# First and last batches of an attention and expert kernel: other carriers for Z and R, another order of work, and the last batch by token tiles

### Which function is being tuned?

```python
x = L0_attn_hidden_states                      # 16 batches x 256 tokens x 128
# attention on layernorm(x): 16 heads of 8
attn = jnp.einsum('bhld,bhrd->bhlr', q, k) * scale
dist = jnp.clip(dist, -64, 8) + 64             # distance of key and query
rel = jnp.einsum('bhld,lrd->bhlr', q, dist_emb[dist]) * scale
attn = jax.nn.softmax(attn + rel, axis=-1)
out = jnp.einsum('bhlr,bhrd->bhld', attn, v)
x = x + out.transpose(0, 2, 1, 3).reshape(B, L, H) @ Wo.T + bo
# experts on layernorm(x): each token goes to one of 8 experts
logits = x @ gate_w.T
sel, rw = argmax(logits), sigmoid(max(logits))
for e in range(8):
    xs = x * (rw * (sel == e))[:, None]
    out = out + (xs @ w_up[e].T) * silu(xs @ w_gate[e].T) @ w_down[e].T
x = x + out
```

### What was edited?

At the start, Z of batch 0 is filled by four DMAs, after ScalarE has cleared it. Seven R blocks are written by VectorE with a masked copy straight from the bank; the other nine are copied whole by ScalarE into RTMP, and GpSimd writes them to R times the block mask. R is no longer cleared. The biases' load goes ahead of the second selection matrix and has a semaphore of its own. The table of distances is made after four R blocks. The first two steps and the last two are written out in an order of their own.

In the steps between, the queries of batch i+2 follow score chunk 8 (before: chunk 10), down, the turn of x2 and the logits come up to a chunk earlier, the second norm goes ahead of the experts' masks, and maximum 14 is taken in the step before.

In the end, the last batch's scores go to four banks, its outputs and experts to banks of their own, its expert stages by token tiles (128 tokens); VectorE makes its 16-bit splits in place of GpSimd. 66 of the warm-ups at the end are left out and none of those at the start. XM is masked by token tiles in every batch.

```diff
 WARM_UPS = {
     ("x_turn", 0): 17, ("project_qk", 0): 2, ("queries", 0): 4, ("max_chunk", 1): 5,
-    ("h_turn", 14): 12, ("x2_turn", 15): 10, ("down", 14): 2, ("logits", 15): 2,
-    ("experts", 15): 3, ("gate_up", 15): 17, ("h_turn", 15): 17, ("down", 15): 13,
+    ("x2_turn", 15): 3, ("logits", 15): 2, ("experts", 15): 2, ("gate_up", 15): 3,
 }
+        def score_bank(bt, n):
+            return (SC[0], SC[1], MX[0], MX[1])[n % 4] if ends(bt) else SC[n % 2]
+            def load_r(bt):
...
+                for a in range(4):
+                    sp.dma_start(R[bt.par][32 * a:32 * a + 32, :, :, :, :]...
-            sp.wait_ge(s_zero, 1)
-            sp.wait_ge(s_qd, x1.count(2, 2))
-            for j in range(4):
-                sp.dma_start(Z[1][32 * j:32 * j + 32, j, :, :],
-                             QD[32 * j:32 * j + 32, :, :]).then_inc(s_z[1], 16)
+            for bt in (x0, x1):
+                sp.wait_ge((s_qzero, s_zero)[bt.b], 1)
+                sp.wait_ge(s_qd, bt.count(2, 2))
+                for j in range(4):
+                    sp.dma_start(Z[bt.b][32 * j:32 * j + 32, j, :, :],
+                                 QD[32 * j:32 * j + 32, :, :]).then_inc(s_z[bt.b], 16)
             load_m(x0)
             write_queries(x2)
+            load_m(x1)
+            load_r(x2)
...
 # ScalarE
-            def relative_block(bt, half, j):
-                act.wait_ge(s_rzero, 2)
-                act.wait_ge(s_rsel_full, R_ORDER[bt.b, half, j])
-                for a in range(4):
-                    rows = slice(QR * a, QR * a + QR)
-                    last = copy(R[bt.par][rows, j, :, QR * half:QR * half + QR, a],
-                                r_bank(bt, half, j)[rows, :].rearrange(...)[:, :, :, a], ACT.Copy)
+            def relative_block(k):
+                b, half, j = R_SHIFTED[k]
+                act.wait_ge(s_rsel_full, R_SELECTED[b, half, j])
+                copy(RTMP[:, 512 * k:512 * k + 512], r_bank(Batch(0, b), half, j)[:, :], ACT.Copy)
 # GpSimd
+            def relative_block(k):
+                b, half, j = R_SHIFTED[k]
+                pool.wait_ge(s_rtmp, k + 1)
+                g.tensor_tensor(R[b][:, j, :, QR * half:QR * half + QR, :], RTMP[...], BLOCK..., ALU.mult)
 # VectorE
-            def stack_first():
-                dve.wait_ge(s_qd, 2)
-                for j in range(4):
-                    v.tensor_scalar(Z[0][:, j, :, :]..., QD[:, :, :]..., BLOCK[:, j:j + 1], None, ALU.mult)
 # TensorE, the step
                 score_chunk(i0, 8)
-                score_chunk(i0, 9)
-                max_chunk(i1, 10)
-                score_chunk(i0, 10)
                 queries(i2, 0)
                 queries(i2, 1)
+                max_chunk(i1, 10)
+                score_chunk(i0, 9)
+                score_chunk(i0, 10)
                 max_chunk(i1, 11)
+                down(m2)
                 score_chunk(i0, 11)
+                x2_turn(m1)
                 score_chunk(i0, 12)
-                down(m2)
                 max_chunk(i1, 12)
-                x2_turn(m1)
                 max_chunk(i1, 13)
+                logits(m1)
                 score_chunk(i0, 13)
-                logits(m1)
                 max_chunk(i1, 14)
 # TensorE, what now follows batch 0's last score chunk
+            keys(x2, 1)
+            pv(x0, 0)
+            keys(x2, 0)
+            keys_far(x2)
+            pv(x0, 1)
+            values(x2)
+            score_chunk(x1, 0)
+            score_chunk(x1, 1)
+            max_chunk(x2, 0)
...
 # TensorE, the end (xd, xp, xl: batches 13, 14, 15)
+            pv(xl, 0)
+            pv(xl, 1)
+            gate_up(xp, 0)
+            down(xd)
+            project_out(xl)
+            gate_up(xp, 1)
+            x2_turn(xl)
+            logits(xl)
+            h_turn(xp)
+            experts(xl)
+            down(xp)
+            gate_up(xl, 0)
+            gate_up(xl, 1)
+            for t in range(NT):
+                h_turn_last(t)
+            for t in range(NT):
+                down_last(t)
```

More of the change, by code:

```diff
@@ L286, in run, with ends, pv_bank, wo_bank @@
         def run(eng, step_all):
-            for i in range(1, NB + 2):
+            for i in range(2, NB - 1):
                 step_all(i // 2, i % 2)
-        x0, x1, x2 = [Batch(0, k) for k in range(3)]
+        xd, xp, xl = [Batch(0, NB - k) for k in (3, 2, 1)]
+        def ends(bt):
+            return bt.b == NB - 1
+        def score_bank(bt, n):
+            return (SC[0], SC[1], MX[0], MX[1])[n % 4] if ends(bt) else SC[n % 2]
+        def pv_bank(bt, half):
+            return SC[0] if ends(bt) and half == 1 else PO
+        def wo_bank(bt):
+            return SC[1] if ends(bt) else BB
+        def gate_bank(bt):
+            return SC[0] if ends(bt) else BC if bt.b == NB - 2 else BB
+        def x2_bank(bt):
+            return BC if ends(bt) else BA
+        def gu_bank(bt, t):
+            return PO if ends(bt) and t == 1 else BA
+        def h_bank(bt, t):
+            return SC[1] if ends(bt) and t == 1 else BB
+        def down_bank(bt, t):
+            return (MX[0], BC)[t] if ends(bt) else BB
+        x0, x1, x2, x3 = [Batch(0, k) for k in range(4)]
         def r_bank(bt, half, j):
@@ L383, in step_all @@
                 late = Batch(trip, u - 2)
-                if late.there():
+                if late.there() and not ends(late):
                     sp.wait_ge(s_yf, late.count(1, 1))
@@ L547, in pv @@
                     pe.wait_ge(s_exp, bt.count(NCH, NCH))
-                if (due := bt.count(2, half)) is not None:
+                if (due := bt.count(2, half)) is not None and not (ends(bt) and half == 1):
                     pe.wait_ge(s_ot, due)
@@ L569, in values, with turn @@
                 last.then_inc(s_v_full, 1)
-            def turn(bank, src, full):
+            def turn(bank, src, full, tiles=range(NT)):
                 o = bank[:, 0:2 * P].bitcast(F16)
                 for s in range(2):
-                    for t in range(NT):
+                    for t in tiles:
                         c = (s * NT + t) * P
@@ L578, in turn, with h_turn_last @@
                 last.then_inc(full, 1)
+            def h_turn_last(t):
+                pe.wait_ge(s_h16, xl.count(2, 2 * t + 2))
+                if t == 0:
+                    pe.wait_ge(s_yf, xp.count(1, 1))
+                turn(h_bank(xl, t), lambda s, t: H16[:, s, t, :, :].rearrange("p a i -> p (a i)"), s_ht_full, (t,))
             def h_turn(bt):
@@ L636, in down, with down_last, down_tile @@
                     return
-                warm_up("down", bt)
                 pe.wait_ge(s_hm, bt.count(2, 2))
[L639 to L643, removed]
+                down_tile(bt, 0)
+                down_tile(bt, 1).then_inc(s_dn_full, 1)
+            def down_last(t):
+                pe.wait_ge(s_hm, xl.count(2, 2 * t + 2))
+                down_tile(xl, t).then_inc(s_dn_full, 1)
+            def down_tile(bt, t):
+                for e in range(NE // 2):
+                    last = three(down_bank(bt, t)[:, D * t:D * t + D], lambda s: HM[:, s, e, P * t:P * t + P],
+                                 lambda s: W16[:, s, WD + D * e:WD + D * e + D], e == 0, e == NE // 2 - 1)
+                return last
             def x2_turn(bt):
@@ L651, in x2_turn @@
                     pe.wait_ge(s_qd, due)
-                turn(BA, lambda s, t: X2N[:, s, t, :], s_x2t_full)
+                if ends(bt):
+                    pe.wait_ge(s_eid, bt.by(-1).count(1, 1))
+                turn(x2_bank(bt), lambda s, t: X2N[:, s, t, :], s_x2t_full)
             def queries(bt, half):
@@ L670, in logits @@
                 pe.wait_ge(s_x2t, bt.count(1, 1))
-                if (due := bt.by(-1).count(1, 1)) is not None:
+                if bt.b == NB - 2:
+                    pe.wait_ge(s_v, bt.by(1).count(1, 1))
+                elif (due := bt.by(-1).count(1, 1)) is not None and not ends(bt):
                     pe.wait_ge(s_yf, due)
                 for t in range(NT):
-                    last = three(BB[:, NE * t:NE * t + NE], lambda s: X2T[:, s, P * t:P * t + P],
+                    last = three(gate_bank(bt)[:, NE * t:NE * t + NE], lambda s: X2T[:, s, P * t:P * t + P],
                                  lambda s: W16[:, s, WG:WG + NE], True, True)
@@ L695, in experts, with gate_up @@
                 for t in range(NT):
-                    last = mm(BB[:, P * t:P * t + P], LID[:, t:t + 1].to_broadcast([P, P]), I16[:, :],
+                    last = mm(gate_bank(bt)[:, P * t:P * t + P], LID[:, t:t + 1].to_broadcast([P, P]), I16[:, :],
                               start=True, stop=True)
                 last.then_inc(s_eid_full, 1)
-            def gate_up(bt):
+            def gate_up(bt, t):
                 if not bt.there():
                     return
[L703 to L716, removed]
+                if t == 0:
+                    warm_up("gate_up", bt)
+                    if bt.fixed and bt.b == 0:
```

(300 more changed lines are left out.)

304 lines of the change are left out of this document (177 added, 127 removed).

### What did one profiled run look like?

One profiled execution on the slowest core, in us unless ns is written; L12 is line 12 of the kernel. 1 busy time (PEld: TensorE's weight loads), 2 busy tenths in 40 slices (PEclk: granted clock), 3 DMA queues, 4 the chain that ended last, 5 costly groups with the idle time before them and its releaser, 6 DMA issues.

```text
span 498.1 us, 19691 instructions
## 1 busy us (share of the span) xinstructions
PE 455.1 (91%) x8280; PEld 384.4 (77%) x8280; DVE 395.9 (79%) x1046; ACT 300.0 (60%) x569; POOL 151.0 (30%) x247
## 2 busy tenths in 40 slices
PE   6688779899999999999999999999999999987887
PEld 2577759697888879796979797888879797966544
DVE  3868357798889898988889898989898987984743
ACT  7479827567474848484756757574839384628010
POOL 5411223051333324241415152333324240213200
PEclk9899999899999999999999999999999999999999
DMA  8000250705344252617070614334252516000000
GB/s 280 26 22 5 86 128 3 199 19 157 70 127 101 97 130 80 146 45 182 4 213 16 190 36 147 81 123 105 97 129 72 147 39 178 3 23 14 1 12 11
DMA packets 43239, 44.11 MB, mean 89 GB/s; under 512 B 6544, under 2 KB 33552, under 8 KB 43024
## 3 DMA queue, kind: packets, MB, share of 16 engines
q1 hardware_dynamic: 40464, 39.19, 28.4%
q10 hardware_dynamic: 2688, 3.67, 3.2%
HBM read 22.01 MB, written 16.78 MB: 78 GB/s over the span
## 4 chain that ended last, share of the span: by engine, by line
PE 65%; ACT 16%; DMA 7%; DVE 5%; issue 4%; SPq 2%; ACTq 0%; POOL 0%; DVEq 0%; POOLq 0%
PE MX L430 10%; PE SC L430 9%; PE PO L554 9%; ACT QP L901 7%; PE MX L437 7%; PE SC L437 7%; ACT PT L861 5%; PE BA L416 3%; PE BA L418 3%; PE BA L417 3%; PE MX L412 2%; DMA Z<-M 2%; DMA turned_q<-QP 2%; DMA Z<-QD 1%; DMA BR<-in_b_rows 1%
## 5 line engine op out<-in xcount | busy, mean ns | idle before, releaser
L1292 DVE TRANSPOSE_TENSOR_REDUCE MXR<-MX 128x16 f32<-128x512 f32 x256 | 176.2, 707 | 31.9 <-PE MX L437 26.1
L861 ACT ACTIVATE PT<-SC 128x512 f32<-128x512 f32 x256 | 146.7, 601 | 48.4 <-PE SC L437 41.5
L430 PE MATMUL MX<-Z,K 128*128 128x128 f16 x832 | 81.3, 221 | 8.8 <-DMA Z<-QD 3.2
L430 PE MATMUL SC<-Z,K 128*128 128x128 f16 x832 | 81.1, 220 | 5.8 <-ACT PT L861 4.4
L437 PE MATMUL MX<-R,TZ 128*128 128x64 f16 x1408 | 71.0, 193 | 0.0
L437 PE MATMUL SC<-R,TZ 128*128 128x64 f16 x1408 | 70.8, 192 | 0.0
L430 PEld LDWEIGHTS MX<-Z,K 128*128 128x128 f16 x832 | 54.2, 98 | 13.4 <-DMA Z<-QD 3.6
L554 PE MATMUL PO<-PT,VS 128*32 128x256 f32 x1024 | 61.9, 382 | 2.2 <-DVE OT L1243 1.8
L437 PEld LDWEIGHTS MX<-R,TZ 128*128 128x128 f16 x1408 | 59.0, 98 | 0.0
L437 PEld LDWEIGHTS SC<-R,TZ 128*128 128x128 f16 x1408 | 58.8, 98 | 0.0
L430 PEld LDWEIGHTS SC<-Z,K 128*128 128x128 f16 x832 | 51.1, 98 | 7.9 <-ACT PT L861 6.1
(11 more groups left out here) (177 smaller groups left out, 1025.4 us busy)
## 6 DMA issues: line engine op xcount, KB each, us to landing
turned_q<-QP SPq DMA_DIRECT2D x28, 512.0 KB, 3.0
R<-turned_q SPq DMA_DIRECT2D x56, 256.0 KB, 4.6
Z<-QD ACTq DMA_DIRECT2D x56, 64.0 KB, 5.0
XF<-in_x SPq DMA_DIRECT2D x16, 128.0 KB, 4.1
XB<-in_x SPq DMA_DIRECT2D x16, 128.0 KB, 3.9
out<-Y SPq DMA_DIRECT2D x16, 128.0 KB, 3.1
PT<-in_sel SPq DMA_DIRECT2D x1, 1024.0 KB, 7.1
Z<-M SPq DMA_DIRECT2D x64, 2.0 KB, 4.7
```

Source lines behind the costliest of these rows:

```text
L430: last = mm(bank[:, P * g:P * g + P], keys_of, Z[bt.par][:, :, g, QR * lb:QR * lb + QR], start=g == 0, stop=g == NG - 1 and not groups, sk ...
L861: copy(PT[bt.par][:, rt, :, QR * lb:QR * lb + QR], SC[n % 2][:, :].rearrange("p (h l) -> p h l", h=NH), ACT.Exp, scale=SCALE).then_inc(s_e ...
L1292: v.tensor_reduce(MXR[:, rt, :].rearrange("p (j g b) -> p g j b", j=4, b=8)[:, :, :, lb], MX[n % 2][:, :].rearrange("p (h l) -> p h l", l= ...
```

### What were the times without the change?

| | |
|---|---|
| median of three runs | 503.13 us |
| the profiled execution | 500.0 us, span 498.1 us |
| PE (TensorE) busy | 455.1 us, 91% |
| DVE (VectorE) busy | 395.9 us, 79% |
| ACT (ScalarE) busy | 300.0 us, 60% |
| POOL (GpSimd) busy | 151.0 us, 30% |
| PE busy from 10 to 80 us | 54.5 us of 70 |
| PE busy from 100 to 400 us | 290.2 us of 300 |
| PE busy from 440 us to the end | 47.0 us of 58.1, warm-ups among it |
| all warm-up matmuls | 104, 25.9 us |

### What was expected?

Between first and last steps TensorE was taken as the bound, busy 290 of 300 us; gains of 1 + 4 + 0.5 + 3 + 6, near 14 us, a little kept back for new waits, gave 490 us, between 482 and 497.

### Did it help?

The edit cost 4.4% of the run time.

The change made the kernel slower: 524.86 us (median of four runs, 522.37 to 526.37) against 502.47 us before (501.57 to 503.89), a ratio of 1.0438 with a 95% interval of 1.0388 to 1.0488. The forecast was 490 us.

A forecast was written before the change was run, and what follows sets the result against it.

The forecast's parts named there:

- Inner steps: Between first and last steps: TensorE-bound, so the other order wins only part of 9.8 us of gaps, put at 1 us.
- The strongest way to the other side: Inner steps: TensorE waits for copies of the queries, over 1 us a batch in some 12 batches, giving 507 us.
- The chance of 0.06 for a slower kernel: Whole kernel: slower 0.06, beside faster 0.88 and within 0.5% 0.06.
- The clock: Start: TensorE idle 2.6 us at Z of batch 2, granted clock 0.83 in the next stretch.
- The start: First steps, where TensorE waits: R blocks 4 us, first Z 0 to 1 us (0.5 summed), Z of batch 2 3 us.
- The saving on ScalarE: Start: twelve R blocks in four 0.45 us pieces, about 21.6 us, become nine copies of about 0.6 us; gain 4 us.
- The wait for Z of batch 2: Start: its DMAs run behind batch 0's attention, values and two score chunks of batch 1; gain 3 us.
- The end: Last steps: fewer warm-ups, earlier turn of x2, masks by token tiles and a last chain in halves gain about 6 us.
- warm-ups: End: they stand in the chain with 2.16 and 3.67 us, part of each only filling a real wait.
- the turn of x2: End: in the last batch it no longer stands behind turn and down of batch 14, about 3.5 us.
- masks by token tiles: End: in the last batch they let gate-up start one tile, 1.2 us, earlier.
- VectorE's splits: End: the last chain goes in two overlapping halves without GpSimd's 1.1 us splits, 1.5 us.

### Why was the prediction wrong?

The main cause of the slower time is one move: on VectorE, the second layer norm was placed ahead of the experts' masks. It made the masked hidden values HM 2.5 us later in each inner step, and TensorE, which now wants them two score chunks earlier for down (the last product of the experts), stood idle for 2.0 us a step; behind that gap its granted clock fell to 0.50 in eight of eleven steps. With that one call put back alone the kernel took 491.0 us instead of 524.9, and the eleven inner steps that were compared 294.4 us instead of 326.0 (294.7 before the change). How much the move costs depends on the order around it: made alone in the kernel before, it cost 13.8 us (515.7 against 501.9), with a gap of 1.6 us and no fall of the clock in the inner steps.

- **Inner steps: a new order "can only win part of 9.8 us of gaps", 1 us.** This is the step that failed. From TensorE's 97% busy time it was taken that a new order could only fill gaps. The norm's move, which is part of the change, is not among the moves that the forecast names for the inner step, and so it was put at nothing; no move was priced from the timeline. The trace of before had what was needed. HM was ready at 247.91 us (247.22 + 0.69) and TensorE came to down at 248.71 us:

```profile
247.22 0.69 DVE L1317 TENSOR_TENSOR HM<-HT,MH 128x1024 f16<-128x1024 f16 x1
...
248.71 0.22 PE L416 MATMUL BB<-W,HM 128*128 128x128 f16 x1
```

  That is a slack of 0.8 us, against a change that puts HM 2.5 us later and down two score chunks earlier. The middle lost 31.4 us where 1 us of gain was forecast. Nor did the other moves win anything: with the norm back in its place the kernel took 491.0 us, with the whole old order of the inner steps 485.7 us.
- **The strongest way to the other side** was sought in the right stage, a wait of over 1 us a batch in the inner steps that would give 507 us, but it named the wrong wait: the one for the copies of the queries. In the changed kernel down covers those, and from 160 to 400 us no wait of TensorE for ScalarE shows. The early queries do cost 1.5 us a step, by ScalarE's exponentials coming late, once down is put back behind chunk 12: with down, the turn of x2 and the logits put back the kernel took 507.9 us, and with the norm put back as well 508.2 us. That these lie near the forecast's 507 us says nothing for it, as they are other kernels. The chance of 0.06 for a slower kernel was too little, as three engines' orders had been changed at once in the stage that repeats some 13 times.
- **The clock.** The forecast looked at the clock only at the start (0.83) and not in the inner steps. With eight warm-up matmuls, which compute nothing that is used, in the gap and nothing else changed, the kernel took 512.5 us at a clock of 1.00 in the inner steps: about 12 of the 34 us that the norm's place cost were the clock, and the rest the gap.
- **The start, 7.5 us forecast.** It gained 1.7 us, measured with the old order of the inner steps and the new start and end. The saving on ScalarE was counted too high: before the change it wrote ten blocks of R in 40 pieces of 0.45 us, 18 us, and not twelve in 21.6 us; the nine whole copies took 0.60 us each, as forecast. ScalarE's busy time up to the first copy of the queries of batch 4 fell from 75.0 to 61.1 us, and TensorE's waits for ScalarE's R blocks (1.4 us) and for VectorE's R behind the first Z (2.9 us) are gone. In their place there are longer waits for VectorE: 3.4 us ahead of maximum chunks (1.3 before), 3.0 us for the joined maxima (0.9 before), and 1.8 us for an R block that VectorE writes. The clock fell to 0.85 and 0.67 between 30 and 50 us, where it had been 1.00, and rose from 0.83 to 1.00 between 10 and 20 us. The wait for Z of batch 2, put at 3 us of gain, shrank only from 3.2 to 2.9 us: its DMAs were issued from 63.45 us on before, and now, behind the last exponentials of batch 0, from 64.95 us on. None of these parts was measured by a run of its own.
- **The end, 6 us forecast.** It gained 9.0 us, again with the old inner steps. The sign was right and the size was low. TensorE's busy time there fell by 12.7 us (78.47 to 65.81), with the 66 warm-ups fewer, at a clock of 0.96 where it had been 1.00; all warm-ups of the kernel took 12.8 us instead of 25.9. Which of the forecast's terms (warm-ups, the turn of x2, masks by token tiles, VectorE's splits) gave the 9.0 us was not measured.

With the order of the inner steps left as before, the new start and end alone took 485.7 us, which lies inside the forecast's range of 482 to 497. That is partly luck, as 5.8 us too much at the start stand against 3.0 us too little at the end.

Of the 2.5 us by which HM comes later, 1.0 us are the longer masks: the mask tiles MH take 1.46 us for four instead of 0.83, and HM 1.66 us for two instead of 1.29. They are that long while GpSimd splits the norm's result beside them, and took 0.83 and 1.29 us again when the norm was moved back. The Trainium skill, in SBUF — State Buffer, section "SBUF: two separate sides", says that VectorE and GpSimd share one pair of ports, and that a VectorE instruction in a mode that uses two ports, or with two inputs in SBUF beside a GpSimd one that reads SBUF, takes turns with GpSimd at it, each for a whole instruction. The lengthening agrees with it; that the ports are the reason was not isolated by a run.

### What carries over to other kernels?

A new order inside a step that repeats is to be priced by slack, before anything else: for each move, when the operand is ready, when the reader comes, and by how much each is shifted. In this kernel an operation that waits for another engine (the norm, 0.90 us for GpSimd) was put ahead of one whose reader is the bottleneck engine, with 0.8 us to spare: such a move is the first to be checked. Moves that lean on each other (queries, down, norm) are tried one at a time: here one call hid a gain of 2.1%, and leaving the inner step alone would have given 3.2%.

### What did the runs show of the hardware?

A gap of 2.0 us on TensorE in an otherwise full stretch was followed by a granted clock of 0.50 in eight of eleven steps and not in the other three, with the same instructions in all. A gap of 1.6 us in the old kernel with the norm alone moved, and waits of 1.5 us in the two kernels with down put back, were not followed by a dip (clock 1.00 from 160 to 400 us in all three). Eight matmuls of 512 columns in the 2.0 us gap kept the clock at 1.00 in all eleven steps, with a wait of 0.3 us left behind them. The Trainium skill, in TensorE: Matmul & The Clock Gate, section "HAM oscillation — how this bites in real kernels", describes a matmul kernel in which a wait comes back in every iteration and the next stretch of matmuls starts at the low clock; the waits there are for DMA and about 3 to 5 us long. This trace agrees with the pattern in eight of eleven steps, and shows it behind waits of 2.0 us for VectorE.
